# Scheduling of a second weight matrix: one row block per turn, one block in its own buffer, sums formed by column blocks

**Trace summary.** One profiled execution on the slowest core, in us unless ns is written; L12 is line 12 of the kernel. 1 busy time (PEld: TensorE's weight loads), 2 busy tenths in 40 slices (PEclk: granted clock), 3 DMA queues, 4 the chain that ended last, 5 costly groups with the idle time before them and its releaser, 6 DMA issues.

```text
span 1272.6 us, 17078 instructions
## 1 busy us (share of the span) xinstructions
PE 1054.4 (83%) x4869; PEld 543.9 (43%) x4913; DVE 973.9 (77%) x1262; ACT 624.8 (49%) x754; POOL 395.2 (31%) x352
## 2 busy tenths in 40 slices
PE   1665555555529989889999999996999999999998
PEld 1444444444325534334444444442444444444443
DVE  5999999999987845565564655669787887887883
ACT  3576777677458923333333333334544444544530
POOL 3554545454430024432322323311111311311311
PEclk9555555555558999999999999998999999999999
DMA  7224441542111469999999898994767777766852
GB/s 264 101 104 193 156 173 69 195 153 110 67 66 67 158 192 263 273 280 287 260 281 268 270 279 250 300 268 161 274 243 270 274 247 255 287 239 250 290 196 99
DMA packets 183119, 268.33 MB, mean 211 GB/s; under 512 B 70272, under 2 KB 135856, under 8 KB 181040
## 3 DMA queue, kind: packets, MB, share of 16 engines
q1 hardware_dynamic: 183088, 267.97, 63.2%
HBM read 151.54 MB, written 100.66 MB: 198 GB/s over the span
## 4 chain that ended last, share of the span: by engine, by line
PE 55%; DVE 21%; issue 12%; DMA 4%; POOL 2%; ACT 2%; SPq 2%; DVEq 1%; POOLq 0%; ACTq 0%
PE psum L1423 25%; PE psum L1392 21%; DVE arena L861 10%; PE psum L1436 4%; PE psum L1366 3%; DVE mx L939 2%; DVE bns L884 2%; DVE arena L866 1%; DMA arena<-in_L_ffn_w_dram 1%; DMA h_spill<-arena 1%; PE psum L1311 1%; DVE am L1087 1%; DVE arena L873 1%; SPq L337 1%; POOL arena L501 1%
## 5 line engine op out<-in xcount | busy, mean ns | idle before, releaser
L1392 PE MATMUL psum<-arena 128*128 128x512 bf16 x1741 | 385.5, 381 | 15.6 <-ACT arena L789 9.2
L1311 PE MATMUL psum<-identf,arena 128*128 128x128 f32 x769 | 196.5, 428 | 169.4 <-DVE arena L866 79.1
L1423 PE MATMUL psum<-arena 128*128 128x512 f16 x1520 | 330.9, 379 | 1.4 <-ACT arena L826 1.4
L1392 PEld LDWEIGHTS psum<-arena 128*128 128x128 bf16 x1776 | 174.2, 98 | 226.6 <-ACT arena L789 11.2
L789 ACT ACTIVATE arena<-psum,cols,sc 128x1024 f32<-128x1024 f32 x111 | 133.7, 1204 | 268.7 <-PE psum L1392 227.0
L1311 PEld LDWEIGHTS psum<-identf,arena 128*128 128x128 f32 x769 | 145.8, 220 | 219.6 <-DVE arena L866 98.5
L1423 PEld LDWEIGHTS psum<-arena 128*128 128x128 f16 x1520 | 148.6, 98 | 181.0 <-ACT arena L826 1.9
L1100 DVE TENSOR_REDUCE hmax<-arena 128x1024 f32 (+1 forms) x111 | 133.5, 1217 | 104.1 <-ACT arena L789 103.7
L809 ACT ACTIVATE arena<-arena,one 128x1024 f32<-128x1024 f32 x125 | 152.4, 1237 | 80.5 <-DMA arena<-h_spill 74.5
L609 POOL TENSOR_TENSOR arena<-arena 128x1024 f32<-128x1024 f32 x32 | 86.3, 2712 | 299.2 <-DMA arena<-x_spill 291.9
L861 DVE TENSOR_TENSOR_SCAN arena<-dec,psum 128x512 f32<-128x512 f32 x128 | 148.6, 1203 | 0.0
(11 more groups left out here) (125 smaller groups left out, 983.6 us busy)
## 6 DMA issues: line engine op xcount, KB each, us to landing
arena<-h_spill SPq DMA_DIRECT2D x128, 512.0 KB, 4.6
h_spill<-arena SPq DMA_DIRECT2D x112, 512.0 KB, 4.2
arena<-in_ctx_dram SPq DMA_DIRECT2D x16, 1024.0 KB, 11.2
x_spill<-arena SPq DMA_DIRECT2D x8, 2048.0 KB, 6.6
arena<-in_L_ffn_w_dram SPq DMA_DIRECT2D x32, 512.0 KB, 4.9
arena<-in_L_ffn_w_dram SPq DMA_DIRECT2D x8, 2048.0 KB, 9.6
arena<-x_spill SPq DMA_DIRECT2D x32, 512.0 KB, 5.4
out_dram<-arena SPq DMA_DIRECT2D x32, 512.0 KB, 2.7
```

What stands on the lines that cost most here:

```text
L1311: last = nc.tensor.transpose(dst(i), src(i), ident)
L1392: last = nc.tensor.matmul(bank(2 * (slot % 2) + h), W1S[jj][:, c, :], xqT(2 * tg_ + h)[:, c, :], start=(c == 0), stop=(c == NC - 1))
L1423: last = nc.tensor.matmul(bank(k), lhs[:, i, :], rhs[:, i, :], start=(i == 0 and not onto), stop=(i == KH - 1), skip_group_check=onto)
```

**Timings so far.**

| | us |
|---|---|
| median of three runs | 1274.12 |
| range of the three | 1273.59 to 1277.79 |
| the profiled execution, its own time | 1274.46 |
| span of its profile | 1272.6 |
| busy in it: TensorE matmul | 1054.4 (83%) |
| busy: VectorE | 973.9 (77%) |
| busy: ScalarE | 624.8 (49%) |
| busy: GpSimd | 395.2 (31%) |
| packets of the DMA queue, as a share of 16 engines' span | 63.2% |

**Reference program.**

```
def reference(x, ctx_2048, g_xattn, g_ffn, time_decay, time_first, w1, b1, w2, b2):
    # x, ctx: (8, 512, 1024) f32; w1: (4096, 1024); w2: (1024, 4096)
    x = x + tanh(g_xattn[0]) * wkv(time_decay, time_first, layernorm(x), ctx)   # scan over 512 steps
    x = x + tanh(g_ffn[0]) * ffn(layernorm(x))
    return x

def ffn(h):
    h = dyn_quant_linear(h, w1, b1)      # (4096 tokens) x (4096 hidden)
    h = gelu(h)                          # exact
    return dyn_quant_linear(h, w2, b2)

def dyn_quant_linear(x, w, b):
    sx = max(max|x| / 127, 1e-8)                 # one scale for the whole tensor
    sw = max(max|w| over each row / 127, 1e-8)   # one scale per output channel
    acc = round(x / sx) @ round(w / sw).T
    return acc * (sx * sw) + b
```

**Change tried.** Row blocks of the second weight are now treated one per turn, where the first turn treated two: the block loaded ahead of turn q is prepared by VectorE behind the third piece of that turn, rounded in it, and its transposes are issued one group later than before. The eighth row block is loaded in four pieces into a buffer of its own (W2G) in the first turn, its maximum is taken at the end of that turn, and it is rounded in the last turn, ahead of the seventh. So the first turn issues three transposes of the second weight instead of eight, and the last turn issues nine instead of four. The sums of weight quarters are formed by blocks of 128 columns instead of blocks of four row tiles, so that column blocks whose rows are there can be done before the others; the loads of h for the first block come later in the last turn. In the first block of the second product ScalarE makes the seed copy ahead of the scaling of the next block's first parts, GpSimd waits with its first bias addition until the eight sums of h for that block are formed, and TensorE waits for all sixteen weight sums in one place. Declarations of the new tiles and semaphores are left out of this diff.

```diff
@@ -146,6 +146,7 @@
...
         U2, E5 = words(X[6], 512), words(X[6] + 512, 512)
+        W2G = [words(a, 1024) for a in (E_W, E_W + 1024, E_W + 2048, X[6] + 2048)]
         HF0 = [words(a, 1024).rearrange("p (i s) -> p i s", i=4)
@@ -247,6 +249,7 @@
...
+        ROW_G = NC - 1
         LAST_Q = NQ - 1
@@ -377,15 +381,15 @@
...
                             load_w1(j + 4, jj % 2)
-                        if first and tg in (1, 2):
-                            u = 2 * jj + tg - 1
-                            transpose_w2(u, u // 4, u % 4)
-                        if not first and tg == 1:
-                            transpose_w2(G0 * q + jj, q, jj)
-                        if first and tg == 2 and jj == 1:
-                            load_w2(1)
+                        if tg == 1 and jj:
+                            transpose_w2(G0 * (q - 1) + jj - 1, q - 1, jj - 1)
+                        if tg == 1 and jj == 0 and not first:
+                            transpose_w2(G0 * (q - 1) - 1, q - 2, G0 - 1)
+                        if first and tg == 3 and jj == 1:
+                            for k in range(4):
+                                sp.dma_start(W2G[k], w2[ROW_G * P:, k * D:(k + 1) * D]).then_inc(w2g_ld, 16)
                         if tg == 2 and jj == 3:
-                            load_w2(q + 1)
+                            load_w2(q)
@@ -410,20 +414,25 @@
...
                             sp.wait_ge(s, H_ST_LAST)
+                    if n == 0:
+                        transpose_w2(23, 5, 3)
+                    if n in (2, 3, 4, 5):
+                        transpose_w2(22 + n, ROW_G, n - 2)
+                    if n in (6, 7, 8, 9):
+                        transpose_w2(22 + n, 6, n - 6)
+                    if n == 5:
+                        sp.wait_ge(w2_b, 28)
                         for q8 in range(3):
                             load_h_part(0, q8)
-                    if 3 <= n < 7:
-                        transpose_w2(25 + n, 7, n - 3)
-                    if n == 7:
+                    if n == 9:
+                        for s in h_st[0:2]:
+                            sp.wait_ge(s, H_ST_LAST + 2 * 16)
+                        for q8 in range(4, 8):
+                            load_h_part(0, q8)
+                    if n == 10:
                         for s in w2_tr:
...
                         load_h_part(0, 3)
-                        sp.wait_ge(w2_b, 4 * NC)
-                        for q8 in range(4, 7):
-                            load_h_part(0, q8)
-                        for s in h_st[0:2]:
-                            sp.wait_ge(s, H_ST_LAST + 2 * 16)
-                        load_h_part(0, 7)
@@ -563,6 +572,7 @@
...
                 nc.gpsimd.partition_all_reduce(ams, amr, P, RMAX).then_inc(amr_ready, 1)
+                nc.gpsimd.tensor_scalar(pool_word, magic_c, 1.0, 0.0, ALU.mult, ALU.add)
@@ -570,11 +580,14 @@
...
-                def round_w2(u, r, slot, k, done):
-                    pool.wait_ge(w2_inv, r + 1)
+                def round_w2(u, inv_at, inv, piece, slot, done):
+                    pool.wait_ge(w2_inv, inv_at)
                     ge(pool, w2_tr[slot], 16 * done)
                     pool.sem_inc(pool_steps, 1)
-                    round_weights(W2B[slot], W2F[:, k // 2, (k % 2) * D:(k % 2 + 1) * D], iw2, w2_b)
+                    round_weights(W2B[slot], piece, inv, w2_b)
+                def w2_piece(k):
+                    return W2F[:, k // 2, (k % 2) * D:(k % 2 + 1) * D]
@@ -584,11 +597,8 @@
...
                     round_w1(G0 * (q - 1) + jj + 3, (jj + 1) % 2, (jj + 3) % G0, 2 * (q - 1) + (jj + 1) // 2 + 1)
-                    if isinstance(q, int):
-                        for u in (2 * jj, 2 * jj + 1):
-                            round_w2(u, u // 4, u % 2, u % 4, u // 2)
-                    else:
-                        round_w2(G0 * q + jj, q, jj % 2, jj, 2 * q + jj // 2)
+                    inv_at = 1 if isinstance(q, int) else q + 1
+                    round_w2(G0 * (q - 1) + jj, inv_at, iw2, w2_piece(jj), jj % 2, 2 * (q - 1) + jj // 2)
@@ -599,10 +609,14 @@
...
                 for k in range(4):
-                    round_w2(28 + k, 7, k % 2, k, 14 + k // 2)
+                    round_w2(24 + k, 2, iw2g, W2G[k], k % 2, 12 + k // 2)
+                for k in range(4):
+                    round_w2(28 + k, NC, iw2, w2_piece(k), k % 2, 14 + k // 2)
...
                 nc.gpsimd.partition_all_reduce(hms, hmr, P, RMAX).then_inc(hmr_ready, 1)
+                pool.wait_ge(hs_ready, 8)
@@ -799,6 +813,7 @@
...
                         act.wait_ge(sw2_row, 1)
+                        act.wait_ge(w2_b, 28)
                         nc.scalar.activation(SROW.rearrange("p (a s) -> p a s", a=2), psum[:, 4:6, :], ACT.Copy
@@ -826,9 +841,13 @@
...
                 def block_act(B, more):
+                    first = isinstance(B, int) and B == 0
+                    if first:
+                        seed(B)
                     if more:
                         scale_h(B + 1, (0, 1))
-                    seed(B)
+                    if not first:
+                        seed(B)
                     if more:
@@ -1100,21 +1119,40 @@
...
+                def prep_w2g():
+                    dve.wait_ge(w2g_ld, 64)
+                    c = am2[:, ROW_G:ROW_G + 1]
+                    for k in range(4):
+                        last = nc.vector.tensor_reduce(am2g[:, k:k + 1], W2G[k], axis=AX, op=ALU.max,
+                                                       apply_absolute_value=True)
+                    own(last)
+                    dve.sem_inc(dve_steps, 1)
+                    own(nc.vector.tensor_reduce(c, am2g, axis=AX, op=ALU.max))
+                    w_scales(c, sw2[:, ROW_G:ROW_G + 1], iw2g).then_inc(w2_inv, 1)
                 def turn_dve(q, jj):
...
                         group_max(NG * (G0 * (q - 1) + jj) + tg_, tg_)
-                        if tg_ == 0 and isinstance(q, int) and jj % 2 == 0:
-                            prep_w2(jj // 2)
-                        if tg_ == 0 and not isinstance(q, int) and jj == 0:
-                            prep_w2(q)
-                def w2_form(dst, a, b, c):
-                    c = slice(4 * c, 4 * c + 4)
-                    nc.vector.tensor_tensor(dst[:, c, :], a[:, c, :], b[:, c, :], ALU.subtract).then_inc(w2f_ready, 1)
+                        if tg_ == 2 and jj == 0:
+                            prep_w2(q - 1)
+                        if tg_ == 2 and jj == 3 and isinstance(q, int):
+                            prep_w2g()
+                formed = []
+                def w2_form(t, c):
+                    dst, a, b, after = {1: (TF1, B12, B11, None), 2: (TF2, B22, TF1, (1, c)),
+                                        3: (TF3, B22, B12, None), 4: (TF4, B21, TF2, (2, c))}[t]
+                    if after:
+                        dve.wait_ge(w2f_ready, formed.index(after) + 1)
+                    c_ = slice(c * P, (c + 1) * P)
+                    nc.vector.tensor_tensor(dst[:, :, c_], a[:, :, c_], b[:, :, c_], ALU.subtract).then_inc(w2f_ready, 1)
+                    formed.append((t, c))
@@ -1127,40 +1165,24 @@
...
                     if n == 15:
-                        w2_form(TF4, B21, TF2, 3)
                         for h in range(2):
...
                     group_max(NG * (NI - 2 * G0) + n, n % 4)
-                    if n == 1:
-                        prep_w2(NC - 1)
-                    if n == 3:
+                    if n == 2:
+                        prep_w2(6)
+                    if n == 4:
                         dve.wait_ge(brow_ld, 16)
                         nc.vector.tensor_scalar(BROW, BROW, tg[:, 1:2], None, ALU.mult).then_inc(brow_ok, 1)
-                    if n == 6:
+                    if n in (6, 7, 10):
                         for s_ in w2_tr:
-                            dve.wait_ge(s_, 16 * 2 * NC)
-                    if n in (6, 7):
-                        w2_form(TF1, B12, B11, 2 * n - 12)
-                        w2_form(TF1, B12, B11, 2 * n - 11)
-                    if n in (8, 9):
-                        w2_form(TF3, B22, B12, 2 * n - 16)
-                        w2_form(TF3, B22, B12, 2 * n - 15)
-                    if n == 10:
-                        dve.wait_ge(w2f_ready, 4)
-                    if n in (10, 11):
-                        w2_form(TF2, B22, TF1, n - 10)
-                    if n == 12:
-                        w2_form(TF2, B22, TF1, 2)
-                        w2_form(TF2, B22, TF1, 3)
-                    if n == 13:
-                        dve.wait_ge(w2f_ready, 12)
-                        w2_form(TF4, B21, TF2, 0)
-                        w2_form(TF4, B21, TF2, 1)
-                    if n == 14:
-                        w2_form(TF4, B21, TF2, 2)
+                            dve.wait_ge(s_, 16 * {6: 12, 7: 14, 10: 16}[n])
```

(17 more changed lines are left out.)

**After the run.** Run time went down by 1.7%.

The changed kernel took 1254.31 us (median of four runs, 1253.08 to 1254.99), against 1274.76 us for the kernel before in the same comparison. The ratio is 0.9834, with a 95% interval of 0.9817 to 0.985. The profiled execution has a span of 1253.2 us, so the spans differ by 19.4 us.

The account below looks back on a forecast made before the run. The prediction took TensorE as the bound where the change acts, so only its idle time could be won: 5 + 2 + 3.5 - 1.5 = 9 us, so 1265 us, with a range of 1258 to 1271 us.

Parts of the forecast that it names:

- about half back, 5 us: First turn of the first product: of TensorE's 9.2 us of waits for gelus, about half, 5 us, would be won.
- 2 us back: Last gelu to first product: four weight sums instead of six follow the thirteenth piece, winning 2 of 8.50 us idle.
- way to the other side: Eighth block's load stalls first turn, late transposes delay second product some 10 us: 1280 us; slower by over 0.3%: 0.06.
- 1.5 us for new waits: Last turn, with nine transposes instead of four, and later loads of h: 1.5 us lost to new waits.
- About 3.5 us: First block of the second product: earlier seed copy and delayed GpSimd bias addition together win about 3.5 us.
- What is won ahead of 900 us carries to the end: From 900 us on TensorE is busy throughout, so time won earlier stays won to the kernel's end.

**Why the prediction was right in direction and wrong in size.**

The prediction was 1265 us with a range of 1258 to 1271 us; the time was 1254.31 us, faster as forecast and below the range. The gain was 19.4 us in the spans where 9 us were forecast.

**The main cause of the outcome.** Two things in the first turn of the first product, both ahead of TensorE, make 17.0 of the 19.4 us. One is that at most one DMA transpose of the second weight stands in each group of 128 hidden units instead of two, ahead of the stores that free the buffers of h. With the early start given to both, leaving six of the eight transposes out of the old kernel took it from 1266.38 to 1257.6 us, and TensorE's waits for gelus from 8.9 to 1.0 us. It is not their number in the turn: with only the last four left out, and two per group still ahead of the other row block's load, the kernel took 1264.9 us and kept a stall of 5.60 us. The other is the one-element GpSimd operation behind the all-reduce: taken out of the new kernel alone it cost 7.7 us (1261.98 against 1254.31 us), added alone to the old one it gave 9.0 us (1266.38 against 1275.37 us). They are separate: without that operation the rest of the change still gave 13.4 us, and the operation gave its gain with the old order. By the medians the two are of like size. In the traces the transposes are the larger: 11.3 us, against 5.7 us for the early start.

**The step that failed: "about half back, 5 us" for the first turn.** It sized the stalls by their waits alone and kept half of them, since the same loads stay. The turn gave all of it, 11.3 us: 9.2 us of waits, 1.35 us of matmuls at the lower clock behind the longest, and 0.7 us that goes with the interruptions themselves, since the profile models the ends of matmuls. The reason given for keeping half was wrong. The other row block's load, which I took for the cause of the stall, is harmless where one transpose per group stands ahead of it: with the load, the maxima and the transposes all back at their old places but one transpose per group, the kernel took 1256.45 us, and the old kernel with six transposes left out kept the 2 MB load as it was. Cutting the load in four changed nothing of the stall (5.60 us against 5.59 us). What took the slack was two transposes in each group; the stores then go into the queue 5.5 us later, and a store behind the 2 MB load frees its buffer some 11 us after its issue.

**A step that was missing.** The prediction did not price the 4.55 us of idle time ahead of the first full group, nor the one line of the diff that removes it. It stood in the profile of the kernel before: GpSimd's first rounding is listed with 80.30 us of idle time released by "issue", that is, by nothing, though its scales were ready 7.1 us earlier. The first full group began 4.0 us earlier after the change, and its matmuls no longer lost 1.7 us at the lower clock: 5.7 us in the traces, more than half of the 9 us that were forecast.

**"2 us back" between the last gelu and the first product: wrong in sign.** The idle time rose from 8.50 to 10.19 us. The prediction blamed two sums that stand between the last maxima. The traces show the whole of VectorE's work behind its wait for the last transposes instead: it ran without a gap, for 28.49 us before and for 14.90 us after, and the last maximum came at its end. That work became 13.6 us shorter, but the wait ended only 8.1 us ahead of TensorE's end instead of 23.3 us, since eight roundings and nine transposes of the second weight now stand in the last turn. This is the prediction's way to the other side, late transposes that hold back VectorE's sums, at 1.7 us instead of 10. In five kernels with the new last turn (in two of them with one transpose less) the last maximum began 14.90 us after that wait every time, while TensorE's end lay anywhere from 845.7 to 854.4 us; the idle time was 8.7 to 10.2 us in them, and 6.2 to 8.5 us in six with the old last turn. The last gelus' waits for stores, 4.86 and 1.37 us, stand beside that path: their maxima began 2.8 and 2.2 us after them. The prediction allowed 1.5 us for new waits elsewhere in its sum; together the two terms, +0.5 us of gain, met a loss of 1.69 us. No run moved the last transposes alone.

**"About 3.5 us" in the first block: right.** It gave 4.11 us. The wait for the seed copy fell from 3.95 to 0.67 us, and the product behind it then ran at 2.4 GHz throughout (3.63 us instead of 5.31 us for the same 16 matmuls), which the prediction had left out; the wait for the copy in the middle of the block rose from 1.39 to 2.27 us. VectorE's pair of sums took 1.29 us instead of 3.32 us once GpSimd waited. The block took 29.0 to 29.3 us in the five traces with the new order and 33.2 to 33.6 us in the six with the old one; no run undid this part alone, so what each of its edits gave is not shown.

**"What is won ahead of 900 us carries to the end": right.** The other fifteen blocks took 367.31 us before and 367.34 us after.

**What to carry to other kernels.**

Where one DMA queue carries both the stores that free buffers and the transposes of a side job, spread the transposes evenly: one per group cost at most 2 us here, two per group cost about 9 us, though the DMA engines were as busy either way (0.94 from 501 to 557 us). When GpSimd's first operation behind an all-reduce is late with "issue" as its releaser, give it a throw-away operation where nothing waits. And price a stall of TensorE with the clock behind it: in the runs of this case waits of 4.55 to 5.6 us cost another 1.35 to 2.9 us in slow matmuls, one of 2.73 us nothing. Last, when work is moved to the end of a phase to relieve its start, look at who waits for it there: VectorE's path to the second product began with its wait for the last transposes, in the kernel before and in the one after.

**What the runs showed of the hardware.**

GpSimd's first ordinary operation behind an all-reduce started 7.1 to 7.2 us late, and a semaphore wait in between hides none of it: 7.15 us with nothing to wait for, 7.1 us behind scales that came 73 us after the all-reduce (449.00 to 456.11 us in the kernel before), and 7.2 us again in the second product. There the eight sums that release it end at 867.48 us and the addition starts at 874.72 us. VectorE's and GpSimd's timeline of the kernel after:

```profile
866.19 1.29 DVE L1308 TENSOR_TENSOR arena<-arena 128x1024 f16<-128x1024 f16 x2
...
874.72 5.32 POOL L623 TENSOR_TENSOR arena<-arena 128x1024 f32<-128x1024 f32 x2 [20.50 <-issue]
```

The Trainium skill, GPSIMD Engine Reference, section 2.1 Instruction dispatch, says that the first call to a freshly loaded kernel pays a code load of about 6 us with no instruction visible in the profile. The gap here, also without a visible instruction, is somewhat longer, and the measured 7.1 to 7.2 us decide; whether it is such a load of code no run here shows.

The DMA engines were busier in the first turn of the faster kernel (1.00 against 0.95 of 501.5 to 557 us) and TensorE never waited. A full DMA share was no sign of a stall. What went with the stall was the place of the stores in the queue, which went in 5.5 us later behind two transposes per group than behind one.
